# The gate's bias moves from a TensorE product to the bias operand of the gate's tanh, and the tanh's two waits become one

## The chip, the cores and the metric

The kernel runs on one core of one Trainium2 chip. The metric is the time of one execution on the device in microseconds. Before the change the median of three runs was 439.58 us (438.99 to 439.74).

## What is computed

The reference has two layers, each added to its input. The first is a conditioned two-layer network with low-rank, per-batch adapters, worked over all tokens at once. The second is a recurrence over the 256 tokens of each of 32 sequences, with a state `h` of 256 numbers per sequence:

```
Wh, Wz = W[:, :D], W[:, D:]
leak = 1.0 - alpha
def step(h, z_t):
    gate  = sigmoid(h @ Wh.T + z_t @ Wz.T + b)
    h_new = tanh(h * leak + gate * z_t)
    return h_new, h_new
```

Here `z` is the output of the first layer and `b` holds one number per feature. Token t needs the state of token t-1, so the 256 steps can't overlap.

## The kernel before, in words

Features lie on the 128 partitions, so 256 features are two chunks (c or m = 0, 1). The columns of a tile are 32 sequences by 16 steps: 512 columns make a block, and there are 16 blocks (`n`) of 16 steps (`s`).

**The recurrence.** The sigmoid is written as a tanh of half its argument. For each block a PSUM bank per chunk, `pre_gate`, collects everything that goes into the gate. A product of a row of ones with three bf16 parts of `b` comes first (`gate_bias`, L347 to L350) and opens the bank. Then come six products of `z` with parts of `Wz` per chunk (`gate_z`), all made a block ahead. In each step `step` (L434) adds twelve small products of the state into 32 columns of the two banks: eight with `h_hi`, the fp16 part of the state (L442), and four with `h_lo`, the rest (L448). The last product of each chunk counts on the semaphore `gate_in`. Then, for each chunk:

- ScalarE, `gate_tanh` (L608): a tanh of the 32 columns into `gl`, a PSUM tile that the profile calls `pre`. Its scale is a register. It waits for two semaphores, `gate_in` and `leaked` (L604 to L607).
- VectorE, `scan` (L748): gate times z plus the leaked state.
- ScalarE, `state_tanh`: two tanhs of the same result, one into `h_hi` (L615), one into `h_all` (L616).
- VectorE, `rest_of_h` (L757): `h_lo` is `h_all` minus `h_hi`. Then `leak_h` (L739) makes the leaked state of the next step and counts on `leaked`.

**Side work.** What the next two blocks need of the first layer, and the gate products of the next block, are cut into pieces that every engine runs at fixed places of the 16 steps (`side_work` of each engine, `early_side_work` of ScalarE between the gate's and the state's tanhs). The order on each engine is the order in which the code is written. On TensorE the pieces stand behind a step's last small product. The two `gate_bias` products of the next block stand in steps 1 and 2, the first products of z in step 8.

**The start.** Some 44 us of loads and set-up come before the first step. In them VectorE scales and splits `b` into `b_part` (L855 to L863), after three tiny loads issued by ScalarE (L645), and TensorE opens the first block's banks with two `gate_bias` products (L550). The conditioning hidden layer has one ScalarE line, L656, that takes a bias per partition from the tile `small_sb`.

Of the kernel before, what the change touches and what calls it, by code (L numbers as in the profile page):

```python
# [7 lines left out]
BF16 = mybir.dt.bfloat16  # L8
F16 = mybir.dt.float16
F32R = mybir.dt.float32r  # L10
ACT = mybir.ActivationFunctionType
ALU = mybir.AluOpType
AX = mybir.AxisListType

P = 128
# [11 lines left out]

def build(nc, x, cond, small, Wt, up, down_in, w1_in, W2, b, out):
    B, D = cond.shape
    C = D // P  # L30
    R = 8
    TB = 512 // B
    NBLK = x.shape[0]
    T = NBLK * TB
    TOK = B * TB
# [7 lines left out]
    with ExitStack() as ctx:  # L43
        def sb(name, shape, dt=F32):
            return ctx.enter_context(nc.sbuf_tensor(name, shape, dt))
# [24 lines left out]
        wz_hi, wz_lo = (sb(f"wz_{w}", [P, C, D], F32R) for w in ("hi", "lo"))  # L70
        ones_bf = sb("ones_bf", [P, TOK], BF16)
        b_rows = sb("b_rows", [P, D])
        b_rest = sb("b_rest", [P, D])
        b_hi = sb("b_hi", [P, D], BF16)
        b_mid = sb("b_mid", [P, D], BF16)
        b_part = sb("b_part", [P, D], BF16)
        w1 = sb("w1", [P, C, D])
# [20 lines left out]
        stat = sb("stat", [B, 8])  # L98
        small_sb = sb("small_sb", [P, 4 * C + C * B + 4 * C * R])
        cols = small_sb[:, 0:4 * C].rearrange("p (i c) -> p i c", c=C)  # L100
        condT = small_sb[:, 4 * C:4 * C + C * B].rearrange("p (c b) -> p c b", c=C)
        biasT = small_sb[:, 4 * C + C * B:].rearrange("p (q c r) -> p q c r", q=4, c=C)
        leak_col = sb("leak_col", [P, C])
        cT = sb("cT", [P, C, B])
        hidT0 = sb("hidT0", [P, C, B])
# [15 lines left out]

        s_cond_in, s_small, s_b, s_w, s_up, s_down, s_w1 = (sem(n) for n in (
            "cond_landed", "small_landed", "b_landed", "w_landed", "up_landed", "down_landed", "w1_landed"))
        s_w2 = [[sem(f"w2_landed{i}{k}") for k in range(C)] for i in range(4)]
        s_zero = sem("zeroed")
        s_parts = sem("weight_parts_ready")
# [27 lines left out]

        gate_in, gate_out = sem("gate_in"), sem("gate_out")
        pre_made = sem("pre_made")
        hi_made, h_made, lo_made = sem("hi_made"), sem("h_made"), sem("lo_made")
        leaked = sem("leaked")

# [6 lines left out]
        def wait(eng, s, value):  # L166

            if value > 0:
                eng.wait_ge(s, value)
# [95 lines left out]
        def _(pe):  # L265
# [49 lines left out]
            def parts_product(cols, w_hi, w_lo, src_hi, src_lo, m, k, part, start=False):  # L315
                product(cols, w_lo if part == "lh" else w_hi, src_lo if part == "hl" else src_hi, m, k, start=start)
# [29 lines left out]

            def gate_bias(n, m):  # L347
                wait(pe, gate_out, 2 * TB * (n - 1))
                pe.matmul(pre_gate[n % 2][m][:, :], b_part[:, m * P:(m + 1) * P], ones_bf[:, :],  # L349
                          start=True, stop=False, skip_group_check=True)  # L350

            def gate_z_f32(m, k, half, stop=False):
# [6 lines left out]
            def gate_z(n, m, k, part):  # L359

                made = z_lo_made if part == "hl" else z_hi_made
                pe.wait_ge(made, 4 * (n - 1) + 2 * (2 - k))
                parts_product(pre_gate[n % 2][m][:, :], wz_hi, wz_lo, z_hi[:, k, :], z_lo[:, k, :], m, k, part)

# [5 lines left out]
            def side_work(s, n):  # L370
# [4 lines left out]
                if mid and s == 1:  # L375
                    up_base(n + 1, 1, 0, ("hh", "lh", "hl"))
                    gate_bias(n + 1, 0)
                if mid and s == 2:
                    up_base(n + 1, 1, 1, ("hh", "lh", "hl"))
                    gate_bias(n + 1, 1)  # L380
                if mid and s == 3:
# [52 lines left out]
            def step(n, s):  # L434
                t = TB * n + s
                if t == 0:
                    return
                for k in range(C):
                    pe.wait_ge(hi_made, 2 * (t - 1) + k + 1)
                    for m in range(C):  # L440
                        for w in range(2):
                            pe.matmul(pre_gate[n % 2][m][:, s * B:(s + 1) * B],  # L442
                                      wh_part[:, w, k, m * P:(m + 1) * P], h_hi[:, k, :],
                                      start=False, stop=False, skip_group_check=True)
                for k in range(C):
                    pe.wait_ge(lo_made, 2 * (t - 1) + k + 1)
                    for m in range(C):
                        mm = pe.matmul(pre_gate[n % 2][m][:, s * B:(s + 1) * B],  # L448
                                       wh_part[:, 0, k, m * P:(m + 1) * P], h_lo[:, k, :],
                                       start=False, stop=(k == C - 1), skip_group_check=True)  # L450
                        if k == C - 1:
                            mm.then_inc(gate_in, 1)

# [93 lines left out]
            down_adapter(1, 1, banks=pre_gate[1])  # L547
            pe.wait_ge(s_parts, 2)
            for m in range(C):
                gate_bias(0, m)  # L550

            for m in range(C):
                for k in range(C):
                    pe.matmul(pre_gate[0][m][:, 0:B], wT[:, k, m * P:(m + 1) * P], condT[:, k, :],
                              start=False, stop=False, skip_group_check=True)
            pe.wait_ge(s_rows, 2)
            for m in (1, 0):
                up_adapter(0, m)
            for k in (1, 0):
                for m in range(C):  # L560
                    mm = gate_z_f32(m, k, 0, stop=(k == 0))
                    if k == 0:
                        mm.then_inc(gate_in, 1)

            pe.wait_ge(s_parts, 4)
            for n in range(NBLK):
# [6 lines left out]
        def _(act):  # L573
# [25 lines left out]
            def gate_tanh(n, s):  # L599
                for c in range(C):  # L600


                    if c == 1:
                        act.wait_ge(leaked, 2 * (TB * n + s) + c + 1)  # L604
                    act.wait_ge(gate_in, 2 * (TB * n + s) + c + 1)
                    if c == 0:
                        act.wait_ge(leaked, 2 * (TB * n + s) + c + 1)  # L607
                    act.activation(gl[c][:, :, 0], pre_gate[n % 2][c][:, s * B:(s + 1) * B],  # L608
                                   ACT.Tanh, scale=gate_scale).then_inc(gate_out, 1)

# [32 lines left out]

            act.wait_ge(s_zero, 1)
            for i in range(3):  # L645
                nc.scalar.dma_start(b_rows[32 * i:32 * i + 1, :],
                                    b.rearrange("(a d) -> a d", a=1)).then_inc(s_b, 16)
            act.wait_ge(s_dve, VARIANCE)
# [50 lines left out]
        def _(dve):  # L699
# [37 lines left out]
            def leak_h(c, state, n, s):  # L737

                dve.scalar_tensor_tensor(gl[c][:, :, 1], state, leak_col[:, c:c + 1],  # L739
                                         zp[:, n % 2, c, s, :, 1], ALU.mult, ALU.add).then_inc(leaked, 1)  # L740

# [51 lines left out]
            def link(ins):  # L793

                chain[0] += 1
                ins.then_inc(s_dve, 1)
                dve.wait_ge(s_dve, chain[0])

            dve.memset(b_rows[:, :], 0.0).then_inc(s_zero, 1)
            dve.wait_ge(s_cond_in, 16)  # L800
# [16 lines left out]

            link(dve.memset(ones_bf[:, :], 1.0))
            link(dve.tensor_scalar(leak_col[:, :], cols[:, 3, :], -2.0, 2.0, ALU.mult, ALU.add))

            def add_bias2(i, bnk):
# [17 lines left out]
            for g in range(G):  # L839
# [14 lines left out]
                              w_unit_col[:, 0:1], None, ALU.mult).then_inc(s_scaled, 1)  # L854
            dve.wait_ge(s_b, 16 * 3)  # L855
            link(dve.memset(b_part[:, :], 0.0))
            link(dve.tensor_scalar(b_rows[:, :], b_rows[:, :], w_unit_col[:, 0:1], None, ALU.mult))
            link(dve.tensor_copy(b_hi[:, :], b_rows[:, :]))
            link(dve.tensor_tensor(b_rest[:, :], b_rows[:, :], b_hi[:, :], ALU.subtract))
            link(dve.tensor_copy(b_mid[:, :], b_rest[:, :]))  # L860
            link(dve.tensor_copy(b_part[0:1, :], b_hi[0:1, :]))
            link(dve.tensor_copy(b_part[32:33, :], b_mid[32:33, :]))
            dve.tensor_tensor(b_part[64:65, :], b_rest[64:65, :], b_mid[64:65, :], ALU.subtract).then_inc(s_parts, 1)  # L863

# [78 lines left out]
```

## Time and profile before

| | |
|---|---|
| median of 3 runs | 439.58 us (438.99 to 439.74) |
| the profiled execution | 438.86 us |
| its span, first to last instruction | 437.0 us |
| PE busy | 419.9 us, 96% |
| weight loads (PEld) busy | 292.0 us, 67% |
| DVE busy | 363.5 us, 83% |
| ACT busy | 263.1 us, 60% |
| gate tanh, L608 | 512 of 182 ns |
| scan, L748 | 512 of 283 ns |
| bias products, L349 | 32 weight loads of 96 ns |

PE is the matrix engine's products, PEld its weight loads, DVE is VectorE, ACT is ScalarE. "L608" is line 608 of the kernel. Some records of products are missing from the trace (16 of the 32 bias products stand in it), the weight loads are all there. The ends of products are modelled, so that busy PE time says little about whether PE has room. An instruction that ScalarE's sequencer runs alone, such as a wait of its own (EVENT_SEMAPHORE), isn't counted as busy.

### The profile page before, as it was taken

What the parts mean: (1) busy time and instruction counts of PE and PEld (TensorE: products, weight loads), DVE (VectorE), ACT (ScalarE), POOL (GpSimd) and SP (SyncE); (2) the same over time, 40 slices, a digit from 0 to 9 for tenths busy, and PEclk for the clock granted to TensorE, in tenths of its full rate; (3) what the DMA queues carried; (4) which work ended last, traced back from release to release, by engine and by line L of the source; (5) the groups of instructions that cost most, each with busy time, mean ns of one, the idle gap of its engine ahead of it and who ended that gap; (6) DMA issues with size and microseconds to landing.
All of it is one profiled execution on the core that took longest, in us unless ns stands there. A gap on an engine that the chain in (4) does not pass through costs nothing.

```text
span 437.0 us, 13552 instructions
## 1 busy us (share of the span) xinstructions
PE 419.9 (96%) x4567; PEld 292.0 (67%) x4583; DVE 363.5 (83%) x1833; ACT 263.1 (60%) x1736; POOL 27.8 (6%) x39
## 2 busy tenths in 40 slices
PE   6999999999999999999999999999999999998896
PEld 3447767667676767667776767666676767676674
DVE  3274888888888888888888888888888888888776
ACT  2023666676767666666766566666766666666543
POOL 2000001010100001010101000010101000010000
PEclk9999999999999999999999999999999999999957
DMA  7960236351624436361515436362515345160301
GB/s 285 423 287 1 97 97 99 94 96 25 135 44 111 85 99 97 99 97 45 122 32 127 70 98 98 97 99 83 97 34 130 49 109 86 50 98 2 49 3 50
DMA packets 11452, 42.66 MB, mean 98 GB/s; under 512 B 1491, under 2 KB 2166, under 8 KB 10358
## 3 DMA queue, kind: packets, MB, share of 16 engines
q0 software_dynamic: 4176, 15.21, 22.3%
q1 hardware_dynamic: 7200, 26.58, 17.6%
q8 instruction: 36, 0.59, 0.5%
q14 instruction: 34, 0.28, 0.2%
q10 hardware_dynamic: 6, 0.00, 0.0%
HBM read 18.19 MB, written 23.59 MB: 96 GB/s over the span
## 4 chain that ended last, share of the span: by engine, by line
PE 91%; DVE 3%; ACT 3%; issue 1%; DMA 1%; SPq 0%; DVEq 0%; ACTq 0%
PE mlp L299 25%; PE pre_gate L442 16%; PE pre_gate L448 13%; PE mlp L333 12%; PE pre_gate L299 11%; PE mlp L274 7%; PE mlp L368 2%; DVE pre L748 2%; ACT h_hi L615 1%; PE pre_gate L480 1%; ACT pre L608 1%; DMA xT<-in_x 1%; PE pre_gate L349 1%; PE pre L274 1%; PE pre_gate L333 0%
## 5 line engine op out<-in xcount | busy, mean ns | idle before, releaser
L748 DVE TENSOR_TENSOR_SCAN pre<-zp,pre 128x64 f32<-128x64 f32 x512 | 121.5, 283 | 43.1 <-ACT pre L608 42.9
L442 PEld LDWEIGHTS pre_gate<-h_hi,wh_part 128*128 128x128 f16 x2040 | 77.8, 97 | 81.0 <-ACT h_hi L615 76.8
L615 ACT ACTIVATE h_hi<-pre 128x32 f16<-128x32 f32 x512 | 96.1, 197 | 55.0 <-DVE pre L748 54.8
L608 ACT ACTIVATE pre<-pre_gate 128x32 f32<-128x32 f32 x512 | 73.6, 182 | 83.8 <-PE pre_gate L448 73.8
L442 PE MATMUL pre_gate<-h_hi,wh_part 128*128 128x32 f16 x2040 | 102.7, 179 | 9.7 <-ACT h_hi L615 8.5
L739 DVE SCALAR_TENSOR_TENSOR pre<-h_all,leak_col,zp 128x32 f32<-128x32 f32 x510 | 105.8, 252 | 0.0
L616 ACT ACTIVATE h_all<-pre 128x32 f32<-128x32 f32 x512 | 95.2, 193 | 0.0
L448 PE MATMUL pre_gate<-h_lo,wh_part 128*128 128x32 f16 x1020 | 85.4, 182 | 0.0
L757 DVE TENSOR_TENSOR h_lo<-h_all,h_hi 128x32 f16<-128x32 f32 x510 | 81.0, 186 | 2.7 <-ACT h_all L616 2.7
L299 PE MATMUL mlp<-xT,down 128*128 128x512 f32 x120 | 68.2, 653 | 2.4 <-DMA xT<-in_x 2.4
L448 PEld LDWEIGHTS pre_gate<-h_lo,wh_part 128*128 128x128 f16 x1020 | 55.9, 97 | 7.4
L333 PE MATMUL mlp<-v_sb,a1T 128*128 128x256 f32 x128 | 39.0, 409 | 0.0
L299 PE MATMUL pre_gate<-z_hi,wz_hi 128*128 128x512 f32 x60 | 33.6, 603 | 0.0
L333 PE MATMUL mlp<-u_sb,b2T 128*128 128x256 f32 x120 | 33.1, 399 | 0.0
L253 POOL DMA_DIRECT2D out<-z_lo x14 | 12.0, 856 | 324.4 <-DVE z_lo L733 324.4
L299 PE MATMUL pre_gate<-z_hi,wz_lo 128*128 128x512 f32 x60 | 32.4, 584 | 0.0
L711 DVE SCALAR_TENSOR_TENSOR zp<-xT,mlp 128x256 f32<-128x256 f32 x64 | 26.0, 409 | 4.5 <-PE mlp L333 4.5
L299 PE MATMUL mlp<-hid_hi,up_hi 128*128 128x512 f32 x60 | 28.9, 482 | 0.0
L589 ACT ACTIVATE z_hi<-zp 128x256 fp32r<-128x256 f32 x60 | 26.1, 434 | 1.8
L299 PE MATMUL mlp<-hid_lo,up_hi 128*128 128x512 f32 x60 | 24.8, 414 | 0.0
L733 DVE TENSOR_TENSOR z_lo<-zp,z_hi 128x256 fp32r<-128x256 f32 x60 | 24.4, 406 | 0.0
L727 DVE TENSOR_TENSOR hid_lo<-hid,hid_hi 128x256 fp32r<-128x256 f32 x60 | 24.3, 407 | 0.0
(122 smaller groups left out, 433.6 us busy)
## 6 DMA issues: line engine op xcount, KB each, us to landing
xT<-in_x SPq DMA_DIRECT2D x16, 512.0 KB, 4.1
w<-in_W SPq DMA_DIRECT2D x8, 1024.0 KB, 15.4
out<-h_all POOLq DMA_DIRECT2D x15, 512.0 KB, 5.4
out<-z_hi SPq DMA_DIRECT2D x14, 512.0 KB, 4.9
out<-z_lo POOLq DMA_DIRECT2D x14, 512.0 KB, 5.3
wT<-in_Wt SPq DMA_DIRECT2D x1, 512.0 KB, 10.6
out<-yT SPq DMA_DIRECT2D x1, 512.0 KB, 2.6
down<-in_down SPq DMA_DIRECT2D x1, 256.0 KB, 2.8
```

The costliest lines, as they stand in the source:

```text
L274: mm = pe.matmul(bnk[j * P // 2:(j + 1) * P // 2, c0 + g * P:c0 + (g + 1) * P] .rearrange("p (s b) -> p s b", s=TB), adapt[:, q, k, b0:b0 ...
L299: return pe.matmul(out_cols, weights[:, k, m * P:(m + 1) * P], src, start=start, stop=stop, skip_group_check=True)
L333: mm = pe.matmul(by_batch(bank[:, :])[:, :, g * BG:(g + 1) * BG], rows[:, g, m * P:(m + 1) * P], src[:, g, :, :, :].rearrange("p s j b -> ...
L442: pe.matmul(pre_gate[n % 2][m][:, s * B:(s + 1) * B], wh_part[:, w, k, m * P:(m + 1) * P], h_hi[:, k, :], start=False, stop=False, skip_gr ...
L448: mm = pe.matmul(pre_gate[n % 2][m][:, s * B:(s + 1) * B], wh_part[:, 0, k, m * P:(m + 1) * P], h_lo[:, k, :], start=False, stop=(k == C - ...
L589: act.activation(z_hi[:, m, half_of(half)], zp[:, n % 2, m, half * SH:(half + 1) * SH, :, 1].rearrange("p s b -> p (s b)"), ACT.Copy).then ...
L608: act.activation(gl[c][:, :, 0], pre_gate[n % 2][c][:, s * B:(s + 1) * B], ACT.Tanh, scale=gate_scale).then_inc(gate_out, 1)
L615: act.activation(h_hi[:, c, :], pre[c][:, :, 1], ACT.Tanh, scale=0.5).then_inc(hi_made, 1)
L616: act.activation(h_all[:, n % 2, c, s, :], pre[c][:, :, 1], ACT.Tanh, scale=0.5).then_inc(h_made, 1)
L739: dve.scalar_tensor_tensor(gl[c][:, :, 1], state, leak_col[:, c:c + 1], zp[:, n % 2, c, s, :, 1], ALU.mult, ALU.add).then_inc(leaked, 1)
L748: dve.tensor_tensor_scan(pre[c].rearrange("p b j -> p (b j)"), zp[:, n % 2, c, s, :, :].rearrange("p b j -> p (b j)"), gl[c].rearrange("p ...
L757: dve.tensor_tensor(h_lo[:, c, :], h_all[:, n % 2, c, s, :], h_hi[:, c, :], ALU.subtract).then_inc(lo_made, 1)
```

## The change

The products of ones and the parts of `b` are gone, with `b`'s loads and splitting. Half of `b` is made once as a column per chunk, `half_b`, and the gate's tanh takes it as its bias operand. The first product of z in a block (part "hh", k = 1) now opens the bank. The two semaphores that the tanh waited for become one per chunk, `gate_ready[c]`, on which both the product's end and the leak count; the tanh waits until both have.

```diff
-            def gate_bias(n, m):
-                wait(pe, gate_out, 2 * TB * (n - 1))
-                pe.matmul(pre_gate[n % 2][m][:, :], b_part[:, m * P:(m + 1) * P], ones_bf[:, :],
-                          start=True, stop=False, skip_group_check=True)
...
+                first = part == "hh" and k == 1
+                if first:
+                    wait(pe, gate_out, 2 * TB * (n - 1))
                 pe.wait_ge(made, 4 * (n - 1) + 2 * (2 - k))
...
-                    gate_bias(n + 1, 0)
...
-                    gate_bias(n + 1, 1)
...
-                            mm.then_inc(gate_in, 1)
+                            mm.then_inc(gate_ready[m], 1)
...
-            pe.wait_ge(s_parts, 2)
-            for m in range(C):
-                gate_bias(0, m)
+            pe.wait_ge(s_scaled, 2)
...
-                    if c == 1:
-                        act.wait_ge(leaked, 2 * (TB * n + s) + c + 1)
-                    act.wait_ge(gate_in, 2 * (TB * n + s) + c + 1)
-                    if c == 0:
-                        act.wait_ge(leaked, 2 * (TB * n + s) + c + 1)
+                    act.wait_ge(gate_ready[c], 2 * (TB * n + s + 1))
                     act.activation(gl[c][:, :, 0], pre_gate[n % 2][c][:, s * B:(s + 1) * B],
-                                   ACT.Tanh, scale=gate_scale).then_inc(gate_out, 1)
+                                   ACT.Tanh, bias=half_b[:, c:c + 1], scale=gate_scale).then_inc(gate_out, 1)
...
-                                         zp[:, n % 2, c, s, :, 1], ALU.mult, ALU.add).then_inc(leaked, 1)
+                                         zp[:, n % 2, c, s, :, 1], ALU.mult, ALU.add).then_inc(gate_ready[c], 1)
...
+            link(dve.tensor_scalar(half_b[:, :], cols[:, 4, :], 0.5, None, ALU.mult))
...
-            dve.wait_ge(s_b, 16 * 3)
-            link(dve.memset(b_part[:, :], 0.0))
-            link(dve.tensor_scalar(b_rows[:, :], b_rows[:, :], w_unit_col[:, 0:1], None, ALU.mult))
...
-            dve.tensor_tensor(b_part[64:65, :], b_rest[64:65, :], b_mid[64:65, :], ALU.subtract).then_inc(s_parts, 1)
```

On ScalarE, one step of the recurrence (here in block 0) stood like this before; `pre0` and `pre1` are the banks in which `gl` lies, and the names in brackets are the semaphores an instruction waits for:

```order
L608 ACTIVATE pre0<-pre_gate00 128x32 [waits leaked,gate_in]
L608 ACTIVATE pre1<-pre_gate01 128x32 [waits gate_in,leaked]
L615 ACTIVATE h_hi<-pre0 128x32 [waits pre_made]
L616 ACTIVATE h_all<-pre0 128x32
L615 ACTIVATE h_hi<-pre1 128x32 [waits pre_made]
L616 ACTIVATE h_all<-pre1 128x32
```

and stands like this now (the lines have moved up by 13):

```order
L595 ACTIVATE pre0<-pre_gate00,half_b 128x32 [waits gate_ready0]
L595 ACTIVATE pre1<-pre_gate01,half_b 128x32 [waits gate_ready1]
L602 ACTIVATE h_hi<-pre0 128x32 [waits pre_made]
L603 ACTIVATE h_all<-pre0 128x32
L602 ACTIVATE h_hi<-pre1 128x32 [waits pre_made]
L603 ACTIVATE h_all<-pre1 128x32
```

The order is the same. Each gate tanh has one more tensor that it reads and one semaphore fewer that it waits for.

On TensorE, steps 1 and 2 of block 0, from the last two products of one step to the first of the next, were:

```order
L448 MATMUL pre_gate<-h_lo,wh_part 128x32 [waits lo_made]
L448 MATMUL pre_gate<-h_lo,wh_part 128x32
L299 MATMUL mlp<-hid_hi,up_hi 128x512
L299 MATMUL mlp<-hid_hi,up_lo 128x512
L299 MATMUL mlp<-hid_lo,up_hi 128x512 [waits hid_lo_made]
L349 MATMUL pre_gate<-ones_bf,b_part 128x512
L442 MATMUL pre_gate<-h_hi,wh_part 128x32 [waits hi_made]
```

and are now:

```order
L442 MATMUL pre_gate<-h_lo,wh_part 128x32 [waits lo_made]
L442 MATMUL pre_gate<-h_lo,wh_part 128x32
L295 MATMUL mlp<-hid_hi,up_hi 128x512
L295 MATMUL mlp<-hid_hi,up_lo 128x512
L295 MATMUL mlp<-hid_lo,up_hi 128x512 [waits hid_lo_made]
L436 MATMUL pre_gate<-h_hi,wh_part 128x32 [waits hi_made]
```

One product of 512 columns fewer stands between two steps' small products there.

## Rows read from the trace of the kernel before

**Rows 1.** The page: the last chain's share by engine; granted TensorE clock in 40 slices.

```profile
PE 91%; DVE 3%; ACT 3%; issue 1%; DMA 1%; SPq 0%; DVEq 0%; ACTq 0%
...
PEclk9999999999999999999999999999999999999957
```

**Rows 2.** ScalarE in order of time: start, length, engine, line, count, [idle before <-releaser].

```profile
50.95 0.29 ACT L608 ACTIVATE pre<-pre_gate 128x32 f32<-128x32 f32 x2 [0.19 <-PE pre_gate L448]
...
56.14 0.29 ACT L608 ACTIVATE pre<-pre_gate 128x32 f32<-128x32 f32 x2 [0.69 <-PE pre_gate L448]
...
168.53 0.29 ACT L608 ACTIVATE pre<-pre_gate 128x32 f32<-128x32 f32 x2 [0.51 <-PE pre_gate L448]
```

**Rows 3.** Steps 1, 3 of block 5: stretch, busy PE, PEld, DVE, ACT, POOL, clock, DMA.

```profile
168.53:170.05 1.52, 1.45 (x16) 1.09 (x18) 1.35 (x8) 0.75 (x6) 0.00 (x0) 1.00 0.81 100
...
171.57:173.08 1.51, 1.23 (x15) 0.78 (x15) 1.35 (x8) 0.75 (x6) 0.00 (x0) 1.00 0.07 11
```

**Rows 4.** All engines in order of time, step 3 of block 5.

```profile
171.57 0.29 ACT L608 ACTIVATE pre<-pre_gate 128x32 f32<-128x32 f32 x2 [0.51 <-PE pre_gate L448]
171.78 0.47 DVE L748 TENSOR_TENSOR_SCAN pre<-zp,pre 128x64 f32<-128x64 f32 x2 [0.16 <-ACT pre L608]
172.11 0.20 ACT L615 ACTIVATE h_hi<-pre 128x32 f16<-128x32 f32 x1 [0.26 <-DVE pre L748]
...
172.38 0.20 ACT L616 ACTIVATE h_all<-pre 128x32 f32<-128x32 f32 x1
172.49 0.31 DVE L757 TENSOR_TENSOR h_lo<-h_all,h_hi 128x32 f16<-128x32 f32 x2
172.72 0.41 DVE L739 SCALAR_TENSOR_TENSOR pre<-h_all,leak_col,zp 128x32 f32<-128x32 f32 x2
172.72 0.25 PEld L448 LDWEIGHTS pre_gate<-h_lo,wh_part 128*128 128x128 f16 x4
...
173.08 0.29 ACT L608 ACTIVATE pre<-pre_gate 128x32 f32<-128x32 f32 x2 [0.51 <-PE pre_gate L448]
```

**Rows 5.** ScalarE lines: count, shortest/median/longest ns, first and last start in us, shape.

```profile
L608 ACT ACTIVATE pre<-pre_gate x512: 182/182/182, 44.5 to 433.3; 128x32 f32<-128x32 f32 x171
...
L656 ACT ACTIVATE hidT<-pre,small_sb x2: 281/284/287, 12.8 to 13.0; 128x32 f32<-128x32 f32 x2
...
L615 ACT ACTIVATE h_hi<-pre x512: 192/197/218, 45.4 to 433.9; 128x32 f16<-128x32 f32 x171
...
L616 ACT ACTIVATE h_all<-pre x512: 192/193/232, 45.5 to 434.0; 128x32 f32<-128x32 f32 x171
...
L605 ACTq EVENT_SEMAPHORE  x256: 17/17/17, 44.5 to 433.3; - x128
...
L579 ACT ACTIVATE hid<-mlp x60: 378/383/432, 28.7 to 384.5; 128x256 f32<-128x256 f32 x60
```

**Rows 6.** The start, in order of time, as in Rows 4.

```profile
12.85 0.47 ACT L656 ACTIVATE hidT<-pre,small_sb 128x32 f32<-128x32 f32 x2 [5.91 <-PE pre L472]
...
29.60 0.76 DVE L703 TENSOR_TENSOR u_sb<-pre,mask 128x256 f32<-128x256 f32 x2 [0.49 <-PE mlp L333]
...
39.45 0.38 PE L349 MATMUL pre_gate<-ones_bf,b_part 128*128 128x512 bf16 x1
...
39.67 0.97 PE L554 MATMUL pre_gate<-small_sb,wT 128*128 128x32 f32 x8
...
41.62 0.42 DVE L711 SCALAR_TENSOR_TENSOR zp<-xT,mlp 128x256 f32<-128x256 f32 x1 [4.05 <-PE mlp L333]
...
44.44 0.75 DVE L727 TENSOR_TENSOR hid_lo<-hid,hid_hi 128x256 fp32r<-128x256 f32 x2
...
45.11 0.46 DVE L748 TENSOR_TENSOR_SCAN pre<-zp,pre 128x64 f32<-128x64 f32 x2
```

**Rows 7.** Stretches at the end, columns as in Rows 3.

```profile
410.25:414.00 3.75, 2.86 (x36) 1.99 (x35) 2.84 (x15) 1.90 (x16) 0.84 (x1) 1.00 0.66 98
414.00:424.20 10.20, 10.05 (x110) 8.09 (x111) 7.82 (x41) 4.98 (x42) 0.00 (x0) 0.50 0.09 18
```

More of the change, by code:

```diff
@@ L25, with build @@
 VARIANCE = 6
-def build(nc, x, cond, small, Wt, up, down_in, w1_in, W2, b, out):
+def build(nc, x, cond, small, Wt, up, down_in, w1_in, W2, out):
     B, D = cond.shape
@@ L70, in build @@
         wz_hi, wz_lo = (sb(f"wz_{w}", [P, C, D], F32R) for w in ("hi", "lo"))
[L71 to L76, printed above, removed]
         w1 = sb("w1", [P, C, D])
@@ L98, in build @@
         stat = sb("stat", [B, 8])
[L99 to L102, printed above, removed]
+        small_sb = sb("small_sb", [P, 5 * C + C * B + 4 * C * R])
+        cols = small_sb[:, 0:5 * C].rearrange("p (i c) -> p i c", c=C)
+        condT = small_sb[:, 5 * C:5 * C + C * B].rearrange("p (c b) -> p c b", c=C)
+        biasT = small_sb[:, 5 * C + C * B:].rearrange("p (q c r) -> p q c r", q=4, c=C)
         leak_col = sb("leak_col", [P, C])
+        half_b = sb("half_b", [P, C])
         cT = sb("cT", [P, C, B])
@@ L120, in build @@
         h_lo = sb("h_lo", [P, C, B], F16)
-        s_cond_in, s_small, s_b, s_w, s_up, s_down, s_w1 = (sem(n) for n in (
-            "cond_landed", "small_landed", "b_landed", "w_landed", "up_landed", "down_landed", "w1_landed"))
+        s_cond_in, s_small, s_w, s_up, s_down, s_w1 = (sem(n) for n in (
+            "cond_landed", "small_landed", "w_landed", "up_landed", "down_landed", "w1_landed"))
         s_w2 = [[sem(f"w2_landed{i}{k}") for k in range(C)] for i in range(4)]
-        s_zero = sem("zeroed")
         s_parts = sem("weight_parts_ready")
@@ L153, in build @@
         z_hi_made, z_lo_made = sem("z_hi_made"), sem("z_lo_made")
-        gate_in, gate_out = sem("gate_in"), sem("gate_out")
+        gate_ready = [sem(f"gate_ready{c}") for c in range(C)]
+        gate_out = sem("gate_out")
         pre_made = sem("pre_made")
         hi_made, h_made, lo_made = sem("hi_made"), sem("h_made"), sem("lo_made")
-        leaked = sem("leaked")
         LAST = NBLK - 1
@@ L361, in gate_z @@
                 made = z_lo_made if part == "hl" else z_hi_made
+                first = part == "hh" and k == 1
+                if first:
+                    wait(pe, gate_out, 2 * TB * (n - 1))
                 pe.wait_ge(made, 4 * (n - 1) + 2 * (2 - k))
-                parts_product(pre_gate[n % 2][m][:, :], wz_hi, wz_lo, z_hi[:, k, :], z_lo[:, k, :], m, k, part)
+                parts_product(pre_gate[n % 2][m][:, :], wz_hi, wz_lo, z_hi[:, k, :], z_lo[:, k, :], m, k, part,
+                              start=first)
             def keep_busy():
@@ L554, in _ @@
                     pe.matmul(pre_gate[0][m][:, 0:B], wT[:, k, m * P:(m + 1) * P], condT[:, k, :],
-                              start=False, stop=False, skip_group_check=True)
+                              start=(k == 0), stop=False, skip_group_check=True)
             pe.wait_ge(s_rows, 2)
@@ L562, in _ @@
                     if k == 0:
-                        mm.then_inc(gate_in, 1)
-            pe.wait_ge(s_parts, 4)
+                        mm.then_inc(gate_ready[m], 1)
+            pe.wait_ge(s_parts, 3)
             for n in range(NBLK):
@@ L642, in side_work @@
                     gelu_hi(n + 2, 1, 0)
[L644 to L647, printed above, removed]
             act.wait_ge(s_dve, VARIANCE)
@@ L797, in link @@
                 dve.wait_ge(s_dve, chain[0])
-            dve.memset(b_rows[:, :], 0.0).then_inc(s_zero, 1)
             dve.wait_ge(s_cond_in, 16)
@@ L816, in _ @@
             last.then_inc(s_cond, 1)
-            link(dve.memset(ones_bf[:, :], 1.0))
             link(dve.tensor_scalar(leak_col[:, :], cols[:, 3, :], -2.0, 2.0, ALU.mult, ALU.add))
+            link(dve.tensor_scalar(half_b[:, :], cols[:, 4, :], 0.5, None, ALU.mult))
             def add_bias2(i, bnk):
@@ L854, in _ @@
                               w_unit_col[:, 0:1], None, ALU.mult).then_inc(s_scaled, 1)
-            dve.wait_ge(s_b, 16 * 3)
-            link(dve.memset(b_part[:, :], 0.0))
-            link(dve.tensor_scalar(b_rows[:, :], b_rows[:, :], w_unit_col[:, 0:1], None, ALU.mult))
[L858 to L862, printed above, removed]
-            dve.tensor_tensor(b_part[64:65, :], b_rest[64:65, :], b_mid[64:65, :], ALU.subtract).then_inc(s_parts, 1)
             dve.wait_ge(mid_made, 2)
@@ L915 @@
     small = [v.reshape(C, P).T for v in (a["L0_cond_ln_gamma"], a["L0_cond_ln_beta"], a["L0_cond_bias1"],
-                                         a["L1_cond_alpha"])]
+                                         a["L1_cond_alpha"], a["L1_cond_b"])]
     small.append(by_partition(a["cond_1024"].T))
@@ L929 @@
         .reshape(4, C, P, 4 * P * R // 2),
-        "b": a["L1_cond_b"],
     }
```

## The prediction

> **What bounds the kernel now.** I read the page's chain first. It lays 91% on PE [rows 1], and by that alone taking products off PE would pay. The next view tests this. Step 1 of block 5 holds a bias product and 1.09 us of weight loads, step 3 has no bias product and only 0.78 us, yet the one takes 1.52 us and the other 1.51 [rows 3]. From the gate tanh of step 1 at 168.53 to that of step 3 at 171.57 it is 3.04 us, two times 1.52 [rows 2, 4]. So a step's length doesn't follow PE's load. PE fills its time with side work, and the chain is drawn through that. What sets the step is the way round the recurrence, read in order of time in step 3 [rows 4]:
>
> - 171.57: the gate tanh of chunk 0, with the product's end as releaser.
> - 171.78: the scan, 0.21 later (0.18 of tanh and 0.03 of handover). The pair takes 0.47 and ends at 172.25. One alone takes 0.28 by the table of the profile, so the second starts some 0.20 behind the first and is held by it, not by its own tanh, which comes 0.1 after the first.
> - 172.38 to 172.58: the last of the four state tanhs (h_all, chunk 1).
> - 172.49 to 172.80: the pair that makes h_lo, the second of which needs that tanh.
> - PE's h_lo weights and products, then the next gate tanh at 173.08.
>
> So a step of 1.52 us is a chain of handovers. The whole way from the first gate tanh at 44.5 to the last at 433.3 [rows 5] is 388.8 us for 255 steps, 1.525 each: a few slow ones, named below, and the rest at 1.517. Whatever makes the tanh of chunk 0 longer or later is paid once in nearly every one of the 256 steps, and PE's side work isn't.
>
> **The bias operand (added).** The gate tanh takes 182 ns in all 512 executions and reads no tensor but its input [rows 5]. The trace has one line of the same 128x32 shape that does take a bias column from SBUF: L656, 281 and 287 ns [rows 5], and those two start 0.47 - 0.284 = 0.185 us apart [rows 6], where the two gate tanhs start 0.29 - 0.182 = 0.105 apart [rows 4, 5]. L656 writes SBUF, as h_all does in 193 ns and h_hi in 197 [rows 5]. So the bias column costs 284 - 193 = 91 ns by the nearest pair; the ends are 281 - 197 = 84 and 287 - 182 = 105. L656 is a Gelu, so part of the difference could be the function; Gelu on 256 columns takes 383 [rows 5], only 190 more than h_all for 224 more columns, which leaves little for that. I take 91.
>
> On the path it counts once per step: the tanh of chunk 0 ends 91 ns later, the scan starts 91 later and all behind it follows. The tanh of chunk 1 would start 0.185 instead of 0.105 after the first, take 0.273 and end at 0.458; its scan is due at 0.21 + 0.09 + 0.20 = 0.50. With 0.03 of handover it just fits, so it adds nothing, or a few ns.
>
> The Trainium skill (ScalarE: Activation LUTs, What ACT_TABLE_LOAD costs) states that each [128,1] pointer operand adds about 93 ns to an ACTIVATE, where an immediate adds none. By that figure the term below would be 252 x 93 = 23.4 us instead of 22.9. The two lines above agree with it (91).
>
> Steps that pay: 256 less four. In step 0 of block 0 the scan waits at 45.11 behind two hid_lo pieces that fill DVE from 44.44 to 45.19 [rows 6]; both tanhs still end before that. Steps 4 to 6 of block 0 take 56.14 - 50.95 = 5.19 us for three [rows 2], 0.64 more than three of 1.517, because PE's side work there (fp32 products of z) does end last; a tanh 0.09 later disappears under that 0.21 a step. 252 x 91 ns = **+22.93 us**.
>
> In steps 14, 15 and 0 ScalarE runs one more activation of 0.38 [rows 5] between the gate's tanhs and the first state tanh. It would start at 0.37, end at 0.75 and, overlapping the next by the 0.08 to 0.09 that the pairs overlap, let h_hi of chunk 0 start at 0.66. That is due at 172.11 - 171.57 + 0.09 = 0.63. It is 0.03 late, but the path goes through chunk 1, which comes 0.18 after chunk 0 and has room; I cost it at nothing, at most 43 x 0.03 = 1.3 us.
>
> **One wait instead of two.** A second wait is an instruction of ScalarE's sequencer, 17 ns, one per tanh [rows 5]. For chunk 0 it is for the leak, and the leaks start at 172.72 and take 0.41 as a pair, so the first (0.25) has ended at 172.97, 0.1 before the tanh at 173.08 that the product releases [rows 4]: the wait is already served. For chunk 1 it stands behind the first tanh's start, with a scan 0.1 us of slack away. So 0 us; the upper bound of the gain is 256 x 17 ns = 4.4 us if it did count in each step, the lower is none. The last count on the new semaphore is the product's, which releases the tanh as before.
>
> **The bias products (removed).** Thirty of the 32 stand in steps 1 and 2, whose length PE doesn't set: 0 us. If PE did bound those steps, each would give back 0.22 us, the distance from the second of the two at 39.45 to the next product at 39.67 [rows 6]: 6.5 us. The bank's opening moves to the first z product of step 8; the wait that goes with it is for tanhs of the block before, eight steps past, so nothing queues behind it.
>
> **The start.** The two bias products at 39.2 and 39.45 stand on PE's way to the adapter products for which the DVE waits until 41.62 [rows 6], and the first z, leak and tanh follow: -2 x 0.22 = **-0.43 us**. The eight DVE instructions on b end ahead of L703 at 29.60, and the DVE then sat idle for 0.49 waiting for PE [rows 6], so they hid under PE and their going gives nothing, nor does the cover go away. Three loads of 1 KB and two memsets go from queues that wait for larger loads then; half_b is one DVE instruction on two columns, early, where DVE goes on to wait for PE. Both 0.
>
> **Sum.** The profiled execution took 438.86 us (span 437.0 and 1.9 around it). 438.86 + 22.93 - 0.43 = 461.36. It lies 0.72 below the median of the runs shown, 439.58, to which the time is compared; so 462.1 us.
>
> **Rivals.**
>
> 1. *The bias is read while the tanh waits.* The engine idles 0.51 us ahead of the tanh [rows 4]; if the column were fetched in that time, nothing of the 91 ns would be on the path. Then 439.58 - 0.43 = 439.2, no change. For it: the idle time. Against: the first L656 had been idle for 5.9 us [rows 6] and is the longer of the two, 287.
> 2. *The removed work counts.* If the read is hidden and the second wait did stand in the way, 439.58 - 0.43 - 4.4 = 434.8; if PE bounds steps 1 and 2, 439.58 - 0.43 - 6.5 = 432.7. Both on the other side of before. Against: equal steps with and without the bias product, and the product's end as the last releaser.
> 3. *The granted clock falls in blocks with side work.* PE does less per us when steps are longer and products fewer. In the last block, where PE had been busy for 2.86 of 3.75 us, the clock went to 0.50 [rows 7], the 1.2 GHz level; before that it stayed at full [rows 1]. There it cost little (6 to 7 steps with little side work). In a block with side work, products would take twice as long and end last: for a block of weight loads like steps 1 and 3, 16 x 0.9 = 15 us at full speed and 30 at half, against 25.7 for 16 longer steps, some 4 us a block; two such blocks give 470. Against: PE stays busy for over 1.2 us of each step of 1.6 even in the lightest step.
> 4. *Chunk 1 decides.* If its tanh starts later than 0.185 after the first, the second scan waits for it. Each 10 ns costs 2.5 us; inside the range.
>
> **Chances.** The forecast, with rival 4, 0.86; rival 1, 0.06; rival 2, 0.04; rival 3, 0.04. The forecast's own range is 252 x 84 = 21.2 and 252 x 105 = 26.5: 438.86 - 0.43 + 21.2 = 459.6 to 439.58 - 0.43 + 26.5 = 465.7. I take 458.5 to 466, with 0.84 inside; it leaves out rivals 1 to 3. A change under 0.2%, 0.9 us, is what a measurement of this kernel can't tell from none. Slower 0.90, same 0.06, faster 0.04.
>
> **What would show it.** The gate tanh's line at 265 to 290 ns instead of 182; the steps at 1.60 to 1.62 us throughout, also in steps 1 and 2; the first tanh at about 44.0 instead of 44.5; the chunk 1 scan still 0.20 behind chunk 0's; no sequencer waits at the tanh; PE less busy by the share that steps got longer. The prediction is wrong if the tanh stays at 182 (rival 1 or 2), if steps stay at 1.52 though the tanh is longer (then the path I read isn't the bound), or if the clock row shows halves before the last block (rival 3).

## The result

The changed kernel takes 459.70 us (median of 4 runs, 459.44 to 460.36) against 439.66 us before: ratio 1.0461, interval 1.0443 to 1.0479. It is slower by 20.0 us; 462.1 had been forecast, with a range of 458.5 to 466.

| | before | after |
|---|---|---|
| span of the profiled execution | 437.0 us | 457.7 us |
| gate tanh of chunk 0 / chunk 1 | 182 / 182 ns | 262 / 253 ns |
| regular step | 1.517 us | 1.600 us |
| PE / PEld busy | 96% / 67% | 96% / 65% |
| DVE / ACT busy | 83% / 60% | 79% / 65% |

The page's chain and clock lines of the changed kernel, as in [rows 1]:

```profile
PE 86%; ACT 6%; DVE 5%; issue 2%; DMA 1%; SPq 0%; DVEq 0%; ACTq 0%
...
PEclk9999999999999999999999999999999999998955
```

The chain still lays most of itself on PE, though PE has 32 products fewer to make than before; 5% of it moved to ACT and DVE. The share at which PE is busy, 96%, didn't change at all, and its weight loads are busy for longer, 298.8 us instead of 292.0, though there are 32 fewer of them. Busy time doesn't show that PE's work got lighter.

One step of the changed kernel in order of time (start, length, engine, line, count), the same step of block 5 as in [rows 4], followed by step 1 and step 3 of that block as stretches (columns of [rows 3]) and the tanh's line (columns of [rows 5]):

```profile
177.13 0.44 ACT L595 ACTIVATE pre<-pre_gate,half_b 128x32 f32<-128x32 f32 x2 [0.51 <-PE pre_gate L442]
177.42 0.47 DVE L731 TENSOR_TENSOR_SCAN pre<-zp,pre 128x64 f32<-128x64 f32 x2 [0.25 <-ACT pre L595]
177.75 0.20 ACT L602 ACTIVATE h_hi<-pre 128x32 f16<-128x32 f32 x1 [0.19 <-DVE pre L731]
...
178.02 0.19 ACT L603 ACTIVATE h_all<-pre 128x32 f32<-128x32 f32 x1
178.13 0.31 DVE L740 TENSOR_TENSOR h_lo<-h_all,h_hi 128x32 f16<-128x32 f32 x2
178.36 0.42 DVE L722 SCALAR_TENSOR_TENSOR pre<-h_all,leak_col,zp 128x32 f32<-128x32 f32 x2
178.37 0.25 PEld L442 LDWEIGHTS pre_gate<-h_lo,wh_part 128*128 128x128 f16 x4
...
178.73 0.26 ACT L595 ACTIVATE pre<-pre_gate,half_b 128x32 f32<-128x32 f32 x1 [0.51 <-PE pre_gate L442]
```

```profile
173.94:175.53 1.59, 1.50 (x16) 0.97 (x16) 1.34 (x8) 0.89 (x6) 0.00 (x0) 1.00 0.79 126
177.13:178.73 1.60, 1.24 (x15) 0.79 (x15) 1.35 (x8) 0.90 (x6) 0.00 (x0) 1.00 0.03 5
```

```profile
L595 ACT ACTIVATE pre<-pre_gate,half_b x512: 252/262/263, 43.3 to 454.0; 128x32 f32<-128x32 f32 x171
```

From tanh to scan it is now 0.29 us (177.13 to 177.42) where it was 0.21 [rows 4]. Everything behind keeps its distance: scan to first h_hi 0.33, h_all to h_lo 0.11, to the h_lo weights 0.24, to the next tanh 0.36. So 0.08 is inserted at one place, once per step. Step 1 lost its bias product (weight loads 0.97 instead of 1.09 [rows 3]) and is as long as step 3 all the same.

The account of the 20.7 us of span, by the first and last starts in the tanh's line here and in [rows 5]: the first tanh at 43.3 instead of 44.5, -1.2; from first to last 410.7 instead of 388.8, +21.9; the rest 3.7 both times. Of the 21.9, 255 x 0.083 = 21.2 is the regular step. The rest is mainly 0.8 us in block 14, where the granted clock fell, less 0.24 that the slow steps of block 0 swallowed. Four other long steps of before (0.73 us together) are gone and three new ones (0.68) have come; the experiments say what they are.

At the start, in order of time:

```profile
39.01 0.97 PE L546 MATMUL pre_gate<-small_sb,wT 128*128 128x32 f32 x8
40.97 0.42 DVE L694 SCALAR_TENSOR_TENSOR zp<-xT,mlp 128x256 f32<-128x256 f32 x1 [3.62 <-PE mlp L329]
43.03 0.42 DVE L722 SCALAR_TENSOR_TENSOR pre<-small_sb,leak_col,zp 128x32 f32<-128x32 f32 x2
43.32 0.58 ACT L595 ACTIVATE pre<-pre_gate,half_b 128x32 f32<-128x32 f32 x2 [2.65 <-DVE pre L722]
```

The products on the state's first value come at 39.01 instead of 39.67 [rows 6]: 0.43 for the two bias products, 0.23 that PE had already gained near 11 us. The leak starts 0.12 us behind the z pieces (41.83 + 1.08 = 42.91), while before 0.53 us passed there. Not all of this belongs to the change, because kernels with the same start differ too: the first tanh of the changed kernel comes at 43.3, in `busy_early` and `no_bias` (below) at 43.7 and 44.1; in `wait_only` and `wait_busy`, which start like the kernel before, it comes at 44.7 and 44.1.

### The profile page after: what moved, and what is told of

It reads as the page before. It is cut to its first block, busy times and chain, and to the rows that moved or that the text cites. A ratio compares the mean times of both kernels' runs of the same rounds, so it can differ in the third digit from the quotient of the medians.

```text
span 457.7 us, 13008 instructions
## 1 busy us (share of the span) xinstructions
PE 438.6 (96%) x4551; PEld 298.8 (65%) x4551; DVE 360.7 (79%) x1824; ACT 296.2 (65%) x1736; POOL 27.9 (6%) x39
## 4 chain that ended last, share of the span: by engine, by line
PE 86%; ACT 6%; DVE 5%; issue 2%; DMA 1%; SPq 0%; DVEq 0%; ACTq 0%
PE mlp L295 19%; PE pre_gate L436 18%; PE pre_gate L442 14%; PE pre_gate L295 11%; PE mlp L329 11%; PE mlp L270 6%; DVE pre L731 4%; ACT pre L595 3%; PE mlp L364 3%; ACT h_hi L602 2%; PE pre_gate L474 1%; DMA xT<-in_x 1%; PE pre L270 1%; PE pre_gate L329 0%; PE pre L482 0%
## 5 line engine op out<-in xcount | busy, mean ns | idle before, releaser
L595 ACT ACTIVATE pre<-pre_gate,half_b 128x32 f32<-128x32 f32 x512 | 112.1, 257 | 86.8 <-PE pre_gate L442 81.1
L436 PEld LDWEIGHTS pre_gate<-h_hi,wh_part 128*128 128x128 f16 x2040 | 79.7, 97 | 100.6 <-ACT h_hi L602 97.8
L436 PE MATMUL pre_gate<-h_hi,wh_part 128*128 128x32 f16 x2040 | 106.5, 180 | 11.2 <-ACT h_hi L602 8.3
L442 PE MATMUL pre_gate<-h_lo,wh_part 128*128 128x32 f16 x1020 | 89.8, 184 | 0.5 <-DVE h_lo L740 0.3
L442 PEld LDWEIGHTS pre_gate<-h_lo,wh_part 128*128 128x128 f16 x1020 | 58.1, 98 | 9.5 <-DVE h_lo L740 0.8
```

The source lines that it names most:

```text
L436: pe.matmul(pre_gate[n % 2][m][:, s * B:(s + 1) * B], wh_part[:, w, k, m * P:(m + 1) * P], h_hi[:, k, :], start=False, stop=False, skip_gr ...
L442: mm = pe.matmul(pre_gate[n % 2][m][:, s * B:(s + 1) * B], wh_part[:, 0, k, m * P:(m + 1) * P], h_lo[:, k, :], start=False, stop=(k == C - ...
```

## The experiments

**Theory.** The bias column makes each gate tanh some 80 ns longer. On chunk 0 this lies on the recurrence's path, on chunk 1 it doesn't; waits and products are off the path. **Rivals.** W: the tanh's waits matter. P: PE sets the step. E: each operand adds its price wherever it stands.

**Undoing the parts.** `wait_only` is the kernel before with the one semaphore per chunk:

```diff
-                    if c == 1:
-                        act.wait_ge(leaked, 2 * (TB * n + s) + c + 1)
-                    act.wait_ge(gate_in, 2 * (TB * n + s) + c + 1)
-                    if c == 0:
-                        act.wait_ge(leaked, 2 * (TB * n + s) + c + 1)
+                    act.wait_ge(gate_ready[c], 2 * (TB * n + s + 1))
```

Expected: 

> The kernel before, with the tanh's two waits on one semaphore per chunk and nothing else changed. Theory (the bias operand on chunk 0's tanh is the whole loss, the waits were served already): gate tanh 182 ns, steps of 1.517 us, first tanh near 44.5, time within 0.9 us of the kernel before (439.7). Rival W (the second wait stood in the way): up to 256 x 17 ns less, 435.3.

`operand_two_waits` is the changed kernel with those lines the other way round. Expected: 

> The changed kernel with the tanh's two old waits, on two semaphores, put back. Theory (the operand is the loss, the waits are off the path): tanh 262 ns, steps of 1.600 us, 459.7 to 461 (merging the waits alone took 1.2 us off the kernel before, without a shorter step). Rival: merging the waits is part of the loss, under 457.

Measured: `wait_only` 438.29 us (0.9965, 0.9952 to 0.9978), 1.2 us under the kernel before; `operand_two_waits` 460.92 us (1.0499 of before, 1.0471 to 1.0527), about 1.2 above the changed kernel, though the two intervals overlap. The regular steps are those of their counterparts, 1.517 and 1.598 us, so W is wrong as a price per step. But it isn't nothing, against the prediction. ScalarE in a step of `wait_only`, then ScalarE and DVE in a step of the kernel before, then in one of `operand_two_waits`:

```profile
171.74 0.27 ACT L604 ACTIVATE pre<-pre_gate 128x32 f32<-128x32 f32 x2 [0.51 <-PE pre_gate L448]
```

```profile
201.90 0.18 ACT L608 ACTIVATE pre<-pre_gate 128x32 f32<-128x32 f32 x1 [0.51 <-PE pre_gate L448]
202.12 0.69 DVE L748 TENSOR_TENSOR_SCAN pre<-zp,pre 128x64 f32<-128x64 f32 x2 [0.16 <-ACT pre L608]
202.30 0.18 ACT L608 ACTIVATE pre<-pre_gate 128x32 f32<-128x32 f32 x1 [0.21 <-issue]
```

```profile
73.06 0.63 ACT L599 ACTIVATE pre<-pre_gate,half_b 128x32 f32<-128x32 f32 x2 [0.51 <-PE pre_gate L442]
73.36 0.66 DVE L735 TENSOR_TENSOR_SCAN pre<-zp,pre 128x64 f32<-128x64 f32 x2 [0.24 <-ACT pre L599]
```

With one wait the tanh of chunk 1 starts 0.27 - 0.18 = 0.09 behind the first instead of 0.105, which no step feels. In a few steps with two waits, though, it starts 0.37 to 0.40 behind with nothing left to wait for ("issue"), and the scans then take 0.66 to 0.69 instead of 0.47. There are two such steps in the profile of before (0.22 and 0.20 us lost; in two more an early Gelu came late, 0.15 each) and nine behind the first step in that of `operand_two_waits` (0.18 to 0.21 each, 1.7 together). In every profile of a kernel with one wait there is none behind the first step.

It is not the wait as such that comes late. The second wait in the steps shown of the kernel before and of `operand_two_waits`, columns of [rows 5]:

```profile
L605 ACTq EVENT_SEMAPHORE  x1: 17/17/17, 201.9 to 201.9; - x1
```

```profile
L596 ACTq EVENT_SEMAPHORE  x1: 17/17/17, 73.4 to 73.4; - x1
```

In the first it ran on time and the tanh behind it came 0.36 us later; in the second, as in seven of the nine, the wait itself came 0.3 us behind the first tanh's start. What the late instructions share is their place. Counted through all of ScalarE's records in the trace, waits included, the four of before are numbers 448, 960, 1600 and 2112, and the nine of `operand_two_waits` are 192, 320, 704, 832, 1216, 1344, 1472, 1856 and 1984: always a multiple of 128 plus 64. VectorE shows the same. In the changed kernel its records 448, 832 and 1856 come some 0.23 us late, and their steps are 0.22 to 0.24 longer. The first of them, in step 6 of block 3, and the same step of block 4:

```profile
130.81 0.47 DVE L731 TENSOR_TENSOR_SCAN pre<-zp,pre 128x64 f32<-128x64 f32 x2 [0.25 <-ACT pre L595]
131.43 0.43 DVE L716 TENSOR_TENSOR z_lo<-zp,z_hi 128x256 fp32r<-128x256 f32 x1
131.77 0.29 DVE L740 TENSOR_TENSOR h_lo<-h_all,h_hi 128x32 f16<-128x32 f32 x2
```

```profile
156.62 0.47 DVE L731 TENSOR_TENSOR_SCAN pre<-zp,pre 128x64 f32<-128x64 f32 x2 [0.25 <-ACT pre L595]
157.01 0.41 DVE L716 TENSOR_TENSOR z_lo<-zp,z_hi 128x256 fp32r<-128x256 f32 x1
157.33 0.31 DVE L740 TENSOR_TENSOR h_lo<-h_all,h_hi 128x32 f16<-128x32 f32 x2
```

These three steps are longer by 0.13 to 0.24 us in all six kernels whose traces have 1896 VectorE records, and by no more than 0.02 in the eight that have 1897 to 1906. So the merged wait, which takes 512 instructions out of ScalarE's order, moved the series onto other instructions, none of which comes late, while the whole change left VectorE with nine records fewer than before (1905) and moved its series into the way. Not every place of the series is late, and why one is stays open.

In the profiles the four late steps of before make 0.7 us. The rest of the 1.2 between the medians stands in no kept profile, and that of `wait_only` is itself no shorter (span 437.3): its first tanh came late, at 44.7, and its clock fell in block 14 (0.7 us, see below).

`no_bias` is the changed kernel without the operand, so without b:

```diff
-                                   ACT.Tanh, bias=half_b[:, c:c + 1], scale=gate_scale).then_inc(gate_out, 1)
+                                   ACT.Tanh, scale=gate_scale).then_inc(gate_out, 1)
```

Expected: 

> The changed kernel without the bias operand on the tanh: b is left out of the computation, everything else is as in the changed kernel. Theory: tanh back at 182 ns, steps back at 1.517 us, the earlier start (first tanh near 43.3) stays, so about 1.1 us under the kernel before: 438.5. Rival W or a loss by the bank being opened in step 8: part of the 20 us stays, above 441. Rival P (PE's products set the step): under 434.

Measured 438.34 us (0.9974, 0.9961 to 0.9986), steps of 1.517 us. The tanh's line, columns of [rows 5]:

```profile
L595 ACT ACTIVATE pre<-pre_gate x512: 177/182/182, 44.1 to 432.7; 128x32 f32<-128x32 f32 x171
```

The one operand is the loss; the moved opening of the bank and the merged wait cost nothing, and taking thirty products off PE gives nothing to the steps (P is wrong). The time is as expected, but its reason was another: the first tanh came at 44.1 and not at 43.3.

**One chunk at a time.** Starting from `wait_only`, one chunk takes b by operand, the other by its product:

```diff
-                    gate_bias(n + 1, 1)
...
-                                   ACT.Tanh, scale=gate_scale).then_inc(gate_out, 1)
+                                   ACT.Tanh, scale=gate_scale, **({"bias": half_b[:, c:c + 1]} if c == 1 else {})).then_inc(gate_out, 1)
```

`operand_chunk1`, expected: 

> Bias by operand in chunk 1 alone, by product in chunk 0, one semaphore per chunk. Theory (only chunk 0's tanh is on the path): chunk 1's tanh takes 252 ns, starts 0.105 to 0.185 after chunk 0's and ends before its scan is due at 0.40 if it starts at 0.105; at 0.185 it ends at 0.44 and costs up to 0.04 + 0.03 a step. So 439.2 with the first and up to 457 with the second. Rival (each operand adds its 80 ns wherever it stands): half of the loss, 449.7.

`operand_chunk0`, with the chunks exchanged, expected: 

> Bias by operand in chunk 0 alone, by product in chunk 1, one semaphore per chunk. Theory: the whole loss, steps of 1.600 us, 459.5 to 460.5. Rival (each operand adds its 80 ns wherever it stands): half of the loss, 449.7.

Measured: chunk 1 alone 438.34 us (0.9974, 0.9960 to 0.9987), chunk 0 alone 458.84 us (1.0432, 1.0412 to 1.0452). E would have had both near 449.7. Chunk 0 alone lies 0.7 under the range expected for it; its trace has none of the three long VectorE steps of the changed kernel, which make 0.68. The start of a step of `operand_chunk1`, then the tanh's lines of `operand_chunk0`:

```profile
170.70 0.18 ACT L607 ACTIVATE pre<-pre_gate 128x32 f32<-128x32 f32 x1 [0.51 <-PE pre_gate L452]
170.79 0.26 ACT L607 ACTIVATE pre<-pre_gate,half_b 128x32 f32<-128x32 f32 x1
170.91 0.47 DVE L747 TENSOR_TENSOR_SCAN pre<-zp,pre 128x64 f32<-128x64 f32 x2 [0.17 <-ACT pre L607]
```

```profile
L607 ACT ACTIVATE pre<-pre_gate,half_b x256: 262/262/265, 43.7 to 453.2; 128x32 f32<-128x32 f32 x128
L607 ACT ACTIVATE pre<-pre_gate x256: 165/167/182, 44.0 to 453.3; 128x32 f32<-128x32 f32 x128
```

The same operand takes its 0.08 us in chunk 1 too (0.26 instead of 0.18), and the scan pair still starts 0.21 behind chunk 0's tanh and takes 0.47. Chunk 1's scan waits for the DVE, not for its tanh, so its 0.08 is free.

**Twice the cost.** `two_operands` makes the scale a column too; `state_operand` puts a column of zeros on the h_all tanh of chunk 1 and leaves out the bias of the Gelu that had priced the operand:

```diff
-                                   ACT.Tanh, bias=half_b[:, c:c + 1], scale=gate_scale).then_inc(gate_out, 1)
+                                   ACT.Tanh, bias=half_b[:, c:c + 1], scale=scale_col[:, 0:1]).then_inc(gate_out, 1)
```

```diff
-                    act.activation(h_all[:, n % 2, c, s, :], pre[c][:, :, 1], ACT.Tanh, scale=0.5).then_inc(h_made, 1)
+                    act.activation(h_all[:, n % 2, c, s, :], pre[c][:, :, 1], ACT.Tanh, scale=0.5,
+                                   **({"bias": zero_col[:, 0:1]} if c == 1 else {})).then_inc(h_made, 1)
...
-                last = act.activation(hidT0[:, m, :], pre_bank[1][:, m * B:(m + 1) * B], ACT.Gelu,
-                                      bias=cols[:, 2, m:m + 1])
+                last = act.activation(hidT0[:, m, :], pre_bank[1][:, m * B:(m + 1) * B], ACT.Gelu)
```

`two_operands`, expected: 

> The changed kernel with the gate tanh's scale as a column in SBUF too, instead of the register (same numbers). Theory (each column operand is fetched for itself before the tanh's first element): tanh near 342 ns, steps of 1.68 us, 479 to 481. Rival (columns are fetched together, or only the first costs): 459.7.

`state_operand`, expected: 

> The changed kernel with a column of zeros as bias of the h_all tanh of chunk 1, which is on the path, and with the conditioning layer's Gelu (the line whose 284 ns priced the operand) without its bias: that bias is left out of the computation. Theory: h_all of chunk 1 goes from 193 to about 273 ns and the step by 80 more to 1.68 us, 479 to 481. The Gelu without the column: 284 less 80 is 204 if the operand costs the same 80 there, so that the Gelu itself was 10 ns longer than a tanh; 193 if the operand cost 91 there. Rival (the operand is costly only on a tanh from and to PSUM): 459.7.

Measured: `two_operands` 504.35 us (1.1485, 1.1466 to 1.1505), `state_operand` 481.58 us (1.0965, 1.0947 to 1.0984). Both were expected at 479 to 481. The second lies 0.6 above that, with 87 ns more per step (1.687) and not 80. The first overshoots by 23 us. In order of time, `two_operands`:

```profile
191.12 0.62 ACT L596 ACTIVATE pre<-pre_gate,half_b,scale_col 128x32 f32<-128x32 f32 x2 [0.51 <-PE pre_gate L443]
191.51 0.56 DVE L732 TENSOR_TENSOR_SCAN pre<-zp,pre 128x64 f32<-128x64 f32 x2 [0.34 <-ACT pre L596]
191.84 0.20 ACT L603 ACTIVATE h_hi<-pre 128x32 f16<-128x32 f32 x1
...
192.10 0.20 ACT L603 ACTIVATE h_hi<-pre 128x32 f16<-128x32 f32 x1
...
192.90 0.35 ACT L596 ACTIVATE pre<-pre_gate,half_b,scale_col 128x32 f32<-128x32 f32 x1 [0.51 <-PE pre_gate L443]
```

The tanh is 0.35, 88 ns more, as the theory has it. But now chunk 1's tanh ends too late, 0.62 behind the first one's start: the pair of scans takes 0.56 instead of 0.47 and the two h_hi are 0.26 apart instead of 0.18. The step grew by 88 for chunk 0 and 88 more for chunk 1, to 1.776. This is the prediction's fourth rival: in the changed kernel chunk 1 was just inside its room, one operand later it is outside.

The lines of `state_operand` that price the operand elsewhere:

```profile
L604 ACT ACTIVATE h_all<-pre x256: 191/192/199, 44.4 to 475.9; 128x32 f32<-128x32 f32 x128
L604 ACT ACTIVATE h_all<-pre,zero_col x256: 282/282/302, 44.6 to 476.0; 128x32 f32<-128x32 f32 x128
...
L641 ACT ACTIVATE hidT<-pre x2: 191/194/198, 12.6 to 12.7; 128x32 f32<-128x32 f32 x2
```

The Gelu without its column takes 194, as a tanh does, so it had paid 284 - 194 = 90, and h_all pays 282 - 192 = 90. The gate tanh pays 262 - 182 = 80.

`scale_constant` leaves the weights' unit out of the scale and asks whether the register explains the ten:

```diff
-                                   ACT.Tanh, bias=half_b[:, c:c + 1], scale=gate_scale).then_inc(gate_out, 1)
+                                   ACT.Tanh, bias=half_b[:, c:c + 1], scale=0.5 / TOP).then_inc(gate_out, 1)
```

Expected: 

> The changed kernel with a constant as the tanh's scale instead of the register (the weights' unit is left out of the gate's scale, the times are the same kind). Theory R (the register had already cost some 10 ns, so the column costs 80 on top of it): tanh of 262 ns stays or falls by up to 10. Theory D (it is the destination: a tanh into PSUM is about 10 ns shorter with or without operand): 262 ns, steps of 1.600 us.

One execution, 459.14 us:

```profile
L595 ACT ACTIVATE pre<-pre_gate,half_b x512: 252/262/263, 43.6 to 453.6; 128x32 f32<-128x32 f32 x171
```

The same 262. Beside a column, the register costs nothing; a tanh with a constant and no column wasn't run, so a register that costs ten only without a column isn't excluded. Another difference between the line of 80 and those of 90 is the destination: the gate tanh writes every other column of a PSUM tile, the other two write SBUF. A tanh that differs in that alone wasn't run either, so the ten stay open.

**The operand off the path.** `act_fill` has ScalarE write b over the next block's banks, with the same kind of column, in free places of steps 0 to 3:

```diff
+            def fill(n, m, cols_):
+                act.activation(pre_gate[n % 2][m][:, cols_],
+                               down[:, :, :].rearrange("p c n -> p (c n)")[:, cols_],
+                               ACT.Identity, bias=b_col[:, m:m + 1], scale=0.0).then_inc(filled, 1)
...
-                                   ACT.Tanh, bias=half_b[:, c:c + 1], scale=gate_scale).then_inc(gate_out, 1)
+                                   ACT.Tanh, scale=gate_scale).then_inc(gate_out, 1)
```

Expected: 

> The bias by the same kind of column operand, but off the path: ScalarE writes it over each pre_gate bank a block ahead (scale 0, bias b, in its free places of steps 0 to 3), the products of z add to it, and the gate tanh has neither operand nor bias; one semaphore per chunk, no products of ones, no splitting of b. Theory (an operand costs only on the path): tanh 182 ns, steps of 1.517 us, 438.3 as without any bias. Rival (ScalarE's added work, some 0.43 us in four steps of each block, delays the next tanh): over 440.

Measured 438.41 us (0.9976, 0.9967 to 0.9986), steps of 1.517. ScalarE in step 1 of block 5:

```profile
169.12 0.19 ACT L607 ACTIVATE h_all<-pre 128x32 f32<-128x32 f32 x1
169.20 0.48 ACT L591 ACTIVATE pre_gate<-down,b_col 128x256 f32<-128x256 f32 x1
169.82 0.18 ACT L599 ACTIVATE pre<-pre_gate 128x32 f32<-128x32 f32 x1
```

0.48 us of work with an operand fits between the last state tanh and the next gate tanh and costs nothing.

**The clock in block 14.** In the changed kernel's profile three steps of block 14 took 0.02, 0.62 and 0.17 us too long. As stretches, columns of [rows 3]:

```profile
413.90:417.00 3.10, 1.92 (x28) 1.31 (x26) 2.61 (x15) 2.44 (x14) 0.00 (x0) 1.00 0.03 8
417.02:420.40 3.38, 3.38 (x25) 2.69 (x25) 1.97 (x10) 1.81 (x12) 0.00 (x0) 0.50 0.00 0
```

PE had been busy for 1.92 of 3.10 us, then the granted clock was 0.50, the 1.2 GHz level, and PE's side work ended last. The kept traces show such a fall in block 14 in all six kernels with longer steps and the old transposes, and in one, `wait_only`, of the five with steps of 1.517. Three kernels start the transposes that keep PE busy three steps earlier:

```diff
-                if n == LAST or (not front and s > 8):
+                if n == LAST or (not front and s > 5):
```

`busy_early` (on the changed kernel), expected: 

> The changed kernel with the idle transposes from step 6 of block 14. Theory: the three steps of block 14 that took 0.02, 0.62 and 0.17 us more than 1.600 in the changed kernel's profile become 1.600, and the time 458.9 (0.8 less). Rival: 459.7.

`chunk1_busy` (on `operand_chunk1`), expected: 

> Bias by operand in chunk 1 and by product in chunk 0, as in the run of that kind, and the four idle transposes that keep TensorE busy start in step 6 of block 14 instead of step 9. Theory (the granted clock falls in block 14 in some executions because PE idles in steps 6 to 8, and each fall costs 0.7 to 0.8 us): no half clock before block 15, 437.3 to 437.8 and less spread. Rival (the fall has another cause, or the transposes get in the way): 438.3 or more.

`wait_busy` (on `wait_only`), expected: 

> The kernel before with one semaphore per chunk and the idle transposes from step 6 of block 14; bias by products in both chunks. If chunk 1's operand and its missing products give nothing, it matches the kernel with chunk 1's operand and early transposes: 437.5 to 438.0. If they were worth the product that the start loses (0.2 us) or more: 438.0 to 438.5.

Measured: `busy_early` 459.03 us (1.0450, 1.0434 to 1.0466), 0.7 under the changed kernel, though the intervals overlap; its clock line has no half before the last block:

```profile
PEclk9999999999999999999999999999999999999995
```

In its profile block 14 is 0.7 us shorter than in the changed kernel's; the transposes themselves lengthen its step 6 by 0.09. `chunk1_busy` 437.76 us (0.9968, 0.9955 to 0.9980; its runs lie within 0.6 us, those of `operand_chunk1` within 2.5). `wait_busy` 438.77 against 440.07 us on its chip (0.9972, 0.9961 to 0.9983). By the ratio this is 438.2 where the others ran, in the second of the ranges expected for it, but its interval reaches into the first. These two and `wait_only` (0.9965) lie 0.3% under the kernel before, as do `no_bias`, `operand_chunk1` and `act_fill` (0.9974 to 0.9976). The intervals overlap, so none is shown to be the best; the change that all share is the merged wait.

## Why the prediction was right, and where it missed

- **The bound.** Right: the steps grew by the tanh of chunk 0 and not by PE, equal with and without the bias product, and `no_bias`, `operand_chunk1` and `operand_chunk0` show each part by itself.
- **The bias operand.** The mechanism was right, the term mis-sized: 91 ns were taken, with 84 to 105 as bounds, and the tanh grew by 80 and the step by 83. The pricing line did pay 90; carrying its price over to a tanh into PSUM was the step that missed, and the lower bound should have reached below 84 because no line with an operand into PSUM stood in the trace. Whether the destination makes the difference is not shown. 255 x 0.083 less what block 0 swallowed is 20.9, not 22.9. The Trainium skill's 93 ns per pointer operand (ScalarE: Activation LUTs, What ACT_TABLE_LOAD costs) is 3 ns above what h_all and the Gelu pay here and 13 above the gate tanh; by the measurement it is 80 to 90 in this kernel.
- **The steps that don't pay.** Right in kind: the four slow steps of block 0 together grew by 0.09 us instead of 0.33.
- **Chunk 1 and the early activations.** Right: the scans stay 0.20 apart and the h_hi after an early Gelu is on time. How tight it was, `two_operands` showed.
- **One wait instead of two.** The 0 came out by luck in the changed kernel: the long steps that went with the second wait (0.73 us) are gone, and the three long VectorE steps (0.68) took their place. By itself the merged wait is worth 1.2 us (`wait_only`), which the prediction put at 0. Its reading of one regular step was right; the rare long steps were not looked for, though they stand in the trace of before. Taking instructions off VectorE was put at nothing too, and those 0.68 go with it.
- **The start.** Forecast -0.43, measured -1.15 in the profile. The two products gave the 0.43. The other 0.23 (PE near 11 us) and 0.42 to 0.5 (the DVE ahead of the first leak) were not forecast. Their cause is open, and kernels with the same start differ by up to 0.8 us.
- **The clock.** Rival 3 with a chance of 0.04 happened in small: one fall in block 14, 0.8 us, not the 8 us and more that it was priced at. Longer steps do go with it (six kernels of six, against one of five). That it would come where PE's side work thins out, and not in a full block, was missed.
- **PE's busy share** was to fall and didn't. The weight loads' share fell from 67 to 65% because the span grew; their time rose.

So the outcome fits, but partly by errors of both signs: -2.0 of operand, -0.7 of start, +0.8 of clock, which make the -1.9 between the 461.36 added up for a profiled execution and the 459.46 of this one.

## What to carry to other kernels

In a recurrence, price an operand by where its instruction stands on the way round, and find that way by comparing steps with and without side work, not by busy shares or by the chain drawn through a full engine. A cost that is 80 ns on the path was free in the other chunk and free in a block-ahead fill. Look also at the rare steps that are longer than the rest. Here what comes late in them goes by its place in its engine's order, so taking out an instruction that lies off the path can still move a delay into the path or out of it.

## What the runs showed that was not expected

- Behind an activation with a column operand the next one starts 0.185 us later, also when that next one has none (`operand_chunk0`); with the operand on the second alone it starts 0.09 behind (`operand_chunk1`).
- A second column costs about as much as the first: 88 ns (262 to 350) after 80.
- On ScalarE and VectorE some instructions with nothing to wait for start 0.2 to 0.3 us late, each numbered 64 more than a multiple of 128 in their engine's order. A kernel with one VectorE instruction more (`state_operand`) has none of the three late ones that the changed kernel has.
